# Scores accumulated onto PSUM banks that another engine has filled with minus the maximum, in a fused cross-attention and expert layer

### Which function is being tuned?

```python
kv_in = jnp.concatenate([context_hidden, draft_hidden], axis=1)
...
scores = jnp.einsum('bhqd,bhkd->bhqk', q, k) * SCALE
probs = jax.nn.softmax(scores, axis=-1)
attn = jnp.einsum('bhqk,bhkd->bhqd', probs, v)
attn = attn.transpose(0, 2, 1, 3).reshape(bsz, draft_len, H * HD)
return attn @ Wo.T
...
x = x + _L0_xattn_ref(_layernorm(x, axis=-1), ctx_2048, ...)
x = x + _L0_ffn_ref(_layernorm(x, axis=-1), ...)
```

### What was edited?

In 41 of the 48 steps the bank is filled with minus the maximum before the scores are made, and the score matmuls accumulate onto it: the first of them no longer starts the bank anew, and the shift matmul is left out. VectorE fills 21 banks with a copy, ScalarE 20, between its two exponentials of an earlier step. VectorE's additions after the scores are gone, and the exponentials wait for the scores alone. The 7 other steps keep the shift matmul. The spread maxima are made two steps earlier in each group (step 8 and ahead of the values, not step 10 and behind them), copied in step 9 and not 11, and the copy for group 1 has a place of its own.

```diff
-VEC_SHIFT = ((5, 6, 7, 8, 10, 11), (2, 3, 4, 5, 6, 7, 8, 9, 11), (2, 3, 4, 5, 6, 7, 8, 9, 11), (2, 5, 6, 7, 8, 9))
-VEC_STEPS = tuple(g * KT + kt for g in range(KVH) for kt in VEC_SHIFT[g])
-MAX_SPREAD = 10
+VEC_SEEDS = ((6, 8, 10), (0, 2, 4, 6, 8, 10), (0, 2, 4, 6, 8, 10), (0, 2, 4, 6, 8, 10))
+ACT_SEEDS = ((5, 7, 9, 11), (1, 3, 7, 9, 11), (1, 3, 7, 9, 11), (1, 3, 5, 7, 9, 11))
+VEC_STEPS = tuple(g * KT + kt for g in range(KVH) for kt in VEC_SEEDS[g])
+ACT_STEPS = tuple(g * KT + kt for g in range(KVH) for kt in ACT_SEEDS[g])
+SEEDED = VEC_STEPS + ACT_STEPS
+MAX_SPREAD, MAX_COPY = 8, 9
...
-        lowered_by = [oraw] + [kv_plain[:, 0, g % 2 * 512:(g % 2 + 1) * 512] for g in range(1, KVH)]
+        lowered_by = [oraw, part(WORK - 512, 512)] + [
+            kv_plain[:, 0, g % 2 * 512:(g % 2 + 1) * 512] for g in range(2, KVH)]
...
# TensorE, scores(s)
+                    if s in VEC_STEPS:
+                        pe.wait_ge(vec_seeded, VEC_STEPS.index(s) + 1)
+                    elif s in ACT_STEPS:
+                        pe.wait_ge(act_seeded, ACT_STEPS.index(s) + 1)
...
-                    pe.matmul(ps_s[s % RING], kh[:, g, keys], q[:, g, 0], start=True, stop=False)
+                    pe.matmul(ps_s[s % RING], kh[:, g, keys], q[:, g, 0], start=s not in SEEDED, stop=False,
+                              skip_group_check=s in SEEDED)
...
# TensorE, the loop
+                    if kt == MAX_SPREAD and g + 1 < KVH:
+                        spread_maxima(g + 1)
                     values(s)
                     if s == 1:
                         spread_maxima(0)
-                    elif kt == MAX_SPREAD and g + 1 < KVH:
-                        spread_maxima(g + 1)
...
# ScalarE, the loop
-                    if s in VEC_STEPS:
-                        act.wait_ge(lowered, VEC_STEPS.index(s) + 1)
-                    else:
-                        act.wait_ge(s_mm, s + 1)
+                    act.wait_ge(s_mm, s + 1)
...
                     act.activation(p[:, s % RING], ps_s[s % RING], ACT.Exp, scale=SCALE).then_inc(p_done, 1)
+                    if s + RING - 1 in ACT_STEPS:
+
+                        act.wait_ge(ph_done, s)
+                        if (s - 1) % KT == 0:
+                            act.wait_ge(acc_begun, (s - 1) // KT + 1)
+                        act.wait_ge(max_copied, (s + RING - 1) // KT + 1)
+                        copy(ps_s[(s - 1) % RING], lowered_by[(s + RING - 1) // KT]).then_inc(act_seeded, 1)
...
# VectorE, the loop
-                    if s + 2 in VEC_STEPS:
-                        dve.wait_ge(s_mm, s + 3)
-                        dve.wait_ge(max_copied, (s + 2) // KT + 1)
-                        dve.tensor_tensor(ps_s[(s + 2) % RING], ps_s[(s + 2) % RING], lowered_by[(s + 2) // KT], ALU.add)\
-                            .then_inc(lowered, 1)
+                    if s + RING in VEC_STEPS:
+                        dve.wait_ge(ph_done, s + 1)
+                        if kt == 0:
+                            dve.wait_ge(acc_begun, g + 1)
+                        dve.wait_ge(max_copied, (s + RING) // KT + 1)
+                        dve.tensor_copy(ps_s[s % RING], lowered_by[(s + RING) // KT]).then_inc(vec_seeded, 1)
```

More of the change, by code:

```diff
@@ L85 @@
 OUT_AT = 3
-VEC_SHIFT = ((5, 6, 7, 8, 10, 11), (2, 3, 4, 5, 6, 7, 8, 9, 11), (2, 3, 4, 5, 6, 7, 8, 9, 11), (2, 5, 6, 7, 8, 9))
-VEC_STEPS = tuple(g * KT + kt for g in range(KVH) for kt in VEC_SHIFT[g])
-MAX_SPREAD = 10
-assert min(VEC_SHIFT[0]) >= 5 and all(min(v) >= 2 for v in VEC_SHIFT)
+VEC_SEEDS = ((6, 8, 10), (0, 2, 4, 6, 8, 10), (0, 2, 4, 6, 8, 10), (0, 2, 4, 6, 8, 10))
[4 more added lines that the diff above has]
+MAX_SPREAD, MAX_COPY = 8, 9
+assert min(SEEDED) >= 5 and len(set(SEEDED)) == len(SEEDED)
 HALVES = tuple(slice(j * D // 2, (j + 1) * D // 2) for j in range(2))
@@ L273, in build @@
         at += D
-        assert at <= WORK
+        assert at <= WORK - 512
         at = 0
@@ L337, in build @@
         part_sums, acc_begun = sem("part_sums"), sem("acc_begun")
-        max_spread, max_copied, lowered = sem("max_spread"), sem("max_copied"), sem("lowered")
+        max_spread, max_copied = sem("max_spread"), sem("max_copied")
+        vec_seeded, act_seeded = sem("vec_seeded"), sem("act_seeded")
         sw_high_done, sw_low_done = sem("sw_high_done"), sem("sw_low_done")
@@ L568, in scores @@
                             pe.wait_ge(acc_begun, (s - RING) // KT + 1)
+                    if s in VEC_STEPS:
+                        pe.wait_ge(vec_seeded, VEC_STEPS.index(s) + 1)
+                    elif s in ACT_STEPS:
+                        pe.wait_ge(act_seeded, ACT_STEPS.index(s) + 1)
                     keys = slice(kt * P, (kt + 1) * P)
-                    pe.matmul(ps_s[s % RING], kh[:, g, keys], q[:, g, 0], start=True, stop=False)
-                    pe.matmul(ps_s[s % RING], kl[:, g, keys], q[:, g, 0], start=False, stop=False)
-                    mm = pe.matmul(ps_s[s % RING], kh[:, g, keys], q[:, g, 1], start=False, stop=s in VEC_STEPS)
-                    if s in VEC_STEPS:
+                    pe.matmul(ps_s[s % RING], kh[:, g, keys], q[:, g, 0], start=s not in SEEDED, stop=False,
+                              skip_group_check=s in SEEDED)
+                    pe.matmul(ps_s[s % RING], kl[:, g, keys], q[:, g, 0], start=False, stop=False,
+                              skip_group_check=s in SEEDED)
+                    mm = pe.matmul(ps_s[s % RING], kh[:, g, keys], q[:, g, 1], start=False, stop=s in SEEDED,
+                                   skip_group_check=s in SEEDED)
+                    if s in SEEDED:
                         mm.then_inc(s_mm, 1)
@@ L942, in _ @@
                         act.activation(ps_acc, ps_s[s % RING], ACT.Exp, scale=SCALE).then_inc(acc_begun, 1)
+                    if s == 2 or (kt == MAX_COPY and g + 1 < KVH):
+                        spread = 0 if s == 2 else g + 1
+                        act.wait_ge(max_spread, spread + 1)
+                        copy(lowered_by[spread], ps_gr).then_inc(max_copied, 1)
                     if (g, kt) in SW_AT:
@@ L949, in _ @@
                         copy(sw_piece(n)[1], sw_piece(n)[0]).then_inc(sw_high_done, 1)
[L950 to L956, removed]
                     if (g and kt == 0) or s == STEPS - 1:
```

### What does the profiler show before the change?

The page is one execution under the profiler, slowest core; times in us unless marked ns, Lnnn a source line. Parts: engine busy times, 40 slices in busy tenths (PEclk is TensorE's granted clock), DMA queues, the critical chain, the costliest instruction groups (busy, mean ns, idle before and its releaser), DMA issues.

```text
span 242.9 us, 3743 instructions; the slowest of 8 cores (239.4 to 242.9 us)
## 1 busy us (share of the span) xinstructions
PE 230.5 (95%) x1134; PEld 175.1 (72%) x1138; DVE 184.4 (76%) x312; ACT 139.0 (57%) x396; POOL 153.0 (63%) x165
## 2 busy tenths in 40 slices
PE   6699989999999997898999999999999999999995
PEld 4387875888677775685778876777676768688884
DVE  1578999837898868979499899979993485577643
ACT  4367763667665766545476855575469656353220
POOL 1068999639997977426377778697768998221000
PEclk9999999999999999998899999999999999999999
DMA  5999613430220000019999400507999999910001
GB/s 134 211 309 229 205 45 76 143 85 3 78 96 0 3 0 0 0 30 298 192 218 238 152 3 0 174 0 114 150 156 228 202 138 159 167 33 3 4 0 43
DMA packets 6915, 26.21 MB, mean 108 GB/s; under 512 B 1392, under 2 KB 2032, under 8 KB 4720
## 3 DMA queue, kind: packets, MB, share of 16 engines
q0 software_dynamic: 1152, 9.44, 24.4%
q1 hardware_dynamic: 5744, 16.54, 23.0%
HBM read 35.15 MB, written 0.26 MB: 146 GB/s over the span
## 4 chain that ended last, share of the span: by engine, by line
PE 74%; DVE 10%; DMA 4%; ACT 3%; POOL 3%; issue 2%; SPq 2%; DVEq 0%; ACTq 0%; POOLq 0%
PE banks L481 6%; PE banks L488 6%; PE banks L472 6%; PE banks L485 6%; PE banks L548 5%; PE banks L740 4%; PE banks L610 4%; PE banks L641 4%; PE banks L572 4%; PE banks L571 4%; PE banks L570 4%; PE banks L607 4%; PE banks L608 4%; DMA kv_plain<-in_wv 4%; PE banks L519 2%
## 5 line engine op out<-in xcount | busy, mean ns | idle before, releaser
L1097 POOL TENSOR_TENSOR work<-work_plain,work 128x512 fp32r<-128x512 f32 x48 | 61.4, 1290 | 23.1 <-ACT work L936 21.9
L933 ACT ACTIVATE work_plain<-banks 128x512 f32<-128x512 f32 x48 | 28.8, 601 | 30.0 <-DVE banks L1302 27.9
L1229 DVE TENSOR_REDUCE mx<-banks 128x1 f32<-128x512 f32 (+1 forms) x48 | 31.7, 683 | 8.4 <-PE banks L548 8.3
L936 ACT ACTIVATE work<-banks 128x512 fp32r<-128x512 f32 x48 | 28.9, 602 | 0.0
L1295 DVE TENSOR_TENSOR banks<-banks,work_plain 128x512 f32<-128x512 f32 x39 | 26.9, 690 | 0.8 <-ACT work_plain L933 0.3
L1041 POOL TENSOR_TENSOR work_plain<-work_plain 128x512 f32<-128x512 f32 x16 | 22.9, 1436 | 5.9 <-issue 4.4
L481 PE MATMUL banks<-work 128*128 128x512 f32 x92 | 26.6, 408 | 0.0
L485 PE MATMUL banks<-work 128*128 128x512 f32 x92 | 25.0, 392 | 0.0
L488 PE MATMUL banks<-work 128*128 128x512 f32 x92 | 24.9, 390 | 0.0
L570 PE MATMUL banks<-q,kv 128*128 128x512 f32 x48 | 24.2, 503 | 0.0
L876 ACT ACTIVATE work_plain<-banks,rr 128x128 f32<-128x128 f32 x64 | 18.3, 377 | 8.5 <-POOL rr L1032 5.1
(11 more groups left out here) (162 smaller groups left out, 509.5 us busy)
## 6 DMA issues: line engine op xcount, KB each, us to landing
kv<-in_wexp POOLq DMA_DIRECT2D x6, 1152.0 KB, 20.6
work_plain<-in_wq SPq DMA_DIRECT2D x4, 1024.0 KB, 8.1
work_plain<-in_wo SPq DMA_DIRECT2D x4, 1024.0 KB, 10.9
work<-in_wexp POOLq DMA_DIRECT2D x2, 1152.0 KB, 22.4
q_plain<-in_ctxt SPq DMA_DIRECT2D x8, 256.0 KB, 3.7
work_plain<-in_sw SPq DMA_DIRECT2D x1, 1536.0 KB, 27.4
kv_plain<-in_wk SPq DMA_DIRECT2D x4, 256.0 KB, 6.0
kv_plain<-in_wv SPq DMA_DIRECT2D x4, 256.0 KB, 8.9
```

Of the source, the lines that this page charges most:

```text
L933: act.activation(p[:, s % RING], ps_s[s % RING], ACT.Exp, scale=SCALE).then_inc(p_done, 1)
L936: act.activation(ph[:, s % RING], ps_s[s % RING], ACT.Exp, scale=SCALE).then_inc(ph_done, 1)
L1097: pool.tensor_tensor(pl[:, s % RING], p[:, s % RING], ph[:, s % RING].bitcast(F32), ALU.subtract)\
L1229: dve.tensor_reduce(mx[:, g % 2, heads[0]:heads[1], c:c + 1].rearrange("p h a -> p (h a)"), ps_m[max_bank(j)][:, 0:count * n].rearrange("p ...
```

### How fast was the old version?

| what | value |
|---|---|
| time, median of 3 runs | 246.19 us (245.83 to 246.38) |
| span of the profiled execution, slowest core | 242.9 us |
| spans of the eight cores | 239.4 to 242.9 us |
| PE busy | 230.5 us, 95% |
| VectorE busy (DVE) | 184.4 us, 76% |
| GpSimd busy (POOL) | 153.0 us, 63% |
| ScalarE busy (ACT) | 139.0 us, 57% |

### Faster or slower?

The kernel now needs 1.0% more time.

The changed kernel takes 248.22 us (median of 4 runs, 247.67 to 248.84) against 246.28 us for the kernel before. The ratio is 1.0103, with a 95% interval of 1.0076 to 1.013: it is slower by about 1%. A drop of 2.2 us had been forecast.

The account below looks back on a forecast made before the run. TensorE was taken to bound the attention loop, GpSimd close behind in the last group. Gains of 1.9 and 0.6 us less a 0.3 us wait gave 2.2 us, so 244.0 us, range 242.4 to 246.3.

Parts of the forecast that it names:

- The eleven dropped matmuls: TensorE's attention loop: 11 shift matmuls fewer at 0.23 us, the last group's six counted at 0.8 us; 1.9 us saved.
- The early spread: Maxima spread two steps earlier, in the first group in the step of VectorE's shifts: a single wait of about 0.3 us.
- The copies that fill the banks: VectorE's 21 copies, 14.5 us at most, replace 20.7 us of additions; ScalarE's 20 add 12 us, with slack: counted nothing.
- The rival that I named: ScalarE's copy between its exponentials delays TensorE's values: 0.2 us at each of 20, 4 us lost, 248.0 us; slower 0.14.
- Recovered stalls: Hidden TensorE stalls of about 1 us in each middle stretch of the loop may partly go: 0.6 us gained.

### Why was the prediction wrong?

The change fills 41 score banks with minus the maximum ahead of the scores, on VectorE (21) and ScalarE (20), in place of 11 matmuls and 30 additions on VectorE, and to be able to do so it spreads the maxima of the next group two steps earlier. The forecast was 244.0 us from 246.2. Measured were 248.2 us, 1.0103 of the kernel before (1.0076 to 1.013).

**The main cause.** The saving on TensorE is real, but TensorE had kept its pace because it ran ahead of the other engines, and the change spent that lead. Spreading the maxima earlier costs 2.2 us of the loop and filling the banks 2.6 us, against 3.3 us that the dropped matmuls and additions give back. On a core at full clock the 48 steps took, in microseconds:

| kernel | loop | step from the row above |
|---|---|---|
| before | 91.3 | |
| before, with the early spread and its copy alone | 93.5 | +2.2 |
| banks not filled at all, shift matmuls and additions gone | 90.2 | -3.3 |
| the change, 41 banks filled | 92.8 | +2.6 |

The sum is +1.5 us. A further 1.1 us came behind the loop, where nothing was changed. The two add up to 2.6 us on that core. The medians rose by 1.9 us (248.22 less 246.28); the ratio of 1.0103 is 2.5 us. The shares hold for this order of the rows: the parts lean on each other, as said below.

**The eleven dropped matmuls, put at 1.9 us: right.** At 0.23 us each they are 2.5 us, and the forecast counted only 0.8 us for the six of the last group, as GpSimd was nearly as busy there. The trace has 11 weight loads fewer. With the filling of banks left out, the loop was 3.3 us shorter than with the early spread alone. In the last group (values of step 34 to those of step 47) this gave 0.7 us, 24.0 to 23.3, and its third values matmul was still late twice, by 0.3 and 0.5 us, so a limit is there. With 5 x 0.23 for the other groups the matmuls come to an estimated 1.9 us. The other 1.4 us came with the lighter VectorE: 0.8 of it is the spread, whose late starts fell from 2.6 to 1.8 us, and the rest is not split up.

**The early spread was put at a single wait of 0.3 us: the step that failed first.** It had been seen that VectorE makes the diagonal of the maxima in the very step in which TensorE now wants it, but the wait was guessed and not worked out from the trace. In the trace of the kernel before the diagonal was made from 128.53 to 129.53 us and the spread came at 131.44: 1.9 us of slack. The move brings the spread ahead of the values of step 8, which began at 127.5, so 3.9 us earlier. 3.9 less 1.9 is a wait of 2.0 us, and the trace would have given it. With the early spread alone TensorE stood still for 1.90 us in that step, and the loop grew by 2.2 us (ratio 1.0119, 1.007 to 1.0168), as much as the whole change loses. In the changed kernel the spread starts only 0.54 us late, since TensorE arrives there late already, held up by a bank that VectorE had not filled. With the diagonal for that spread made a step earlier the changed kernel's loop fell by 0.6 us and its ratio to 1.0062 (1.0038 to 1.0086).

**The copies that fill the banks were counted at nothing, ScalarE's because each had "about one step of slack", VectorE's as shorter work than the additions: the second step that failed, and the larger.** Filling cost 2.6 us in all. With VectorE's 21 copies left out of the change the loop was 1.5 us shorter and the ratio 1.0006 (0.9986 to 1.0026). With ScalarE's 20 left out the loop was 0.8 us shorter; its total has no ratio. The mechanism is to be seen in the late starts. A bank of the ring of three must be read by both exponentials, then filled, then scored, where before it could be scored at once; and VectorE comes to the copy behind its running sum and other work (a search of maxima, or the addition of an output head). The scores of a group's eleventh tile started 0.3 to 0.5 us late in every group. A mean share of busy time (VectorE 71 of 93 us) hides that. The additions they replaced were as long (0.69 us), but sat behind the scores, where only ScalarE waited, and ScalarE had time: while it waited 27.9 us for VectorE, TensorE was without a matmul for 0.5 of 91.3 us.

**The rival that I named was the right kind and the wrong size.** ScalarE's copy between its two exponentials delays the high half, GpSimd's subtraction and the third values matmul: that matmul's late starts went from 0.7 to 2.1 us, and back to 0.8 with those copies left out. I had put it at 4 us, 0.2 at each of 20 copies; it was 0.8 us net. That its total, 248.0 us, lies next to the measured 248.2 is luck. It shows in a few steps, such as the fourth, and not at each copy. VectorE's copies, which I had booked as a relief, cost more (1.5 us).

**Recovered stalls, put at 0.6 us: the reading under it was wrong, and the changed kernel shows little of it.** The forecast took the 0.8 us by which 105 matmuls of 0.23 us fall short of a 25 us stretch for hidden stalls. But behind each projection of an output head the second score matmul starts 0.63 us after the first and not 0.23; there are 12 such places in the loop, four of them in that stretch, and all 12 are as long in the changed kernel. Starts of the first values matmul, late by 0.7 us in all before, are late by 0.3 in the changed kernel; but 0.35 us of the 0.5 recovered is one place, at the start of the last group, and it goes as well when only the spread is moved and every addition on VectorE stays. So 0.2 us at most of it went for the reason that was given.

**Not foreseen: the output's store.** It was waited for 2.5 us in place of 1.4. A packet of 8 KB of instructions falls on the store in the four kernels whose trace has 444 VectorE instructions, the changed one among them, on all eight cores, and the last eight 1 KB packets of the store start only when it has ended. With 462 (the kernel before) it comes some 12 us ahead of the end, and with 402 no such packet comes in the last 25 us. Eighteen memsets at the start of VectorE's program, nothing else, took the packet out of the last 4.4 us on all eight cores, and the store landed in 1.8 to 2.0 us against 2.2 to 2.4 in the changed kernel. On the chip of that run the total could not be told apart from the kernel before (0.9931 to 1.0054), so the microsecond is shown in the traces and not in the time.

The Trainium skill, in "DMA: Bandwidth & Descriptors", section "Issuing engines are not separate DMA queues", says that DMAs started by ScalarE, SyncE or GpSimd all run on the same 16 DMA engines and interleave. The packet here is on an instruction queue of its own (q14 in the view), and the trace shows it in the way of the store all the same: it took 0.3 to 1.1 us on the eight cores, against 0.3 to 0.6 in the kernel before, where no store was near, and the store's last packets trickled behind it at 9 to 19 GB/s for 0.7 us.

**What stays open.** The parts aren't independent: left out singly, the copies give back 1.5 and 0.8 us, together 2.6. Putting the spread behind the values of its step did not help but cost 1.2 us more (ratio 1.0149, 1.0109 to 1.019), as the copy of the maxima, and with it the filling of the next group's first banks, came later. Whether another order of the copies would make the change pay was not tried. Nor was the filling run with the spread left in its old place. That VectorE's program is the one that the packet belongs to is inferred from the counts and from the 18 instructions, as the trace does not name its engine. ScalarE's count does not go with it: the packet is late with 545 and with 505 ScalarE instructions, and in time with both.

### What carries over to other kernels?

Where the bounding engine runs ahead of the rest, price a change by slack at each hand-over, not by busy time: for each instruction that is moved earlier, read in the trace when its operand was ready, and subtract. In this kernel, work moved from behind a matmul to ahead of it, on a ring that is just deep enough, went onto the path though it got no longer and its engine had less to do. And before a microsecond at the end of a kernel is put down to the change, look at what else was on the DMA queues there: here 18 instructions more in one engine's program moved a fetch by more than 10 us.

### What did the hardware show that was not expected?

- An 8 KB instruction packet under the final store of 256 KB made its halves land in 2.2 to 2.4 us (median) in place of 1.8 to 2.0, and the wait for its end longer (2.3 to 2.6 us against 1.4 to 1.6, changed kernel and kernel before, all cores).
- VectorE's multiplication of two SBUF operands and GpSimd's subtraction, which also reads and writes SBUF, hardly run together. The diagonal takes 0.69 us alone, but with no banks filled it took 1.79 us, when it began 0.01 us behind a subtraction of 1.26 us:

```profile
126.28 1.26 POOL L1106 TENSOR_TENSOR work<-work_plain,work 128x512 fp32r<-128x512 f32 x1 [0.56 <-ACT work L948]
126.29 1.79 DVE L370 TENSOR_TENSOR work<-idt,mtop 128x512 fp32r<-128x512 f32 x1
```

It ended 0.54 us behind GpSimd's. The copies from SBUF to PSUM kept their 0.68 to 0.70 us throughout. The Trainium skill, in "SBUF — State Buffer", section "SBUF: two separate sides", says that VectorE with two SBUF inputs and GpSimd take turns on a shared pair of ports, each for its whole instruction. These rows agree to within 0.15 us: VectorE ended 0.54 us behind GpSimd, where a whole diagonal alone takes 0.69. It is also why the spread waited 1.7 us in the kernel with no copies, where VectorE had the least to do: 1.1 us of that is the stretched diagonal.
